# The token stage's feature map: one argument for each head with both exponentials taken from it, chunk scores of 32-row products over four PSUM banks, and another order of the turns

### What does this kernel compute?

```python
h = tok(x)                        # adaptive embedding: 4 tables, each with a projection, x sqrt(256)
h = h + attn(layernorm(h), ...)   # linear attention with a hedgehog feature map, causal by chunks
h = h + ffn(layernorm(h), ...)    # softmax attention over all tokens, with experts of nested width

def _hedgehog(x, w, b):                       # x: (b, head, n, 32)
    y = jnp.einsum('bhnd,ed->bhne', x, w) + b
    return jnp.concatenate([jnp.exp(y), jnp.exp(-y)], axis=-1)        # 64 features

q, k, v = (split(x @ W.T) for W in (Wq, Wk, Wv))
q, k = _hedgehog(q, fmq_w, fmq_b), _hedgehog(k, fmk_w, fmk_b)
def step(S, inp):                             # one chunk of tokens of every head
    qi, ki, vi = inp
    attn = jnp.where(mask, jnp.einsum('bhcd,bhed->bhce', qi, ki), 0.0)
    intra = jnp.einsum('bhce,bhev->bhcv', attn, vi)
    inter = jnp.einsum('bhcd,bhdv->bhcv', qi, S)
    return S + jnp.einsum('bhcd,bhcv->bhdv', ki, vi), intra + inter
o = o * rsqrt(mean(o * o, axis=-1) + eps) * rms_w
return o @ Wo.T
```

### What does the change do?

Wq and Wk are folded with the feature weight alone, without the negated copy, so the feature map has four products of 512 columns for a block and not eight (each of 6 matmuls); ACT makes two exponentials from each bank, one with scale 1 and one with scale -1. Positive and negative features of a head now lie in two different tiles with the same 32 partitions, so the scores of a head are the sum of two 32-row products and not one 64-row product. The scores of the four row groups go to four banks, whose rest also holds the outputs, the state update and the transposed outputs. The state is kept as block-diagonal 128 x 128 tiles, its update is 16 products of 32 columns and four additions, and the turn has a new order on PE, ACT and DVE. The scores of a chunk wait for the last chunk's state and output.

```diff
-        bank = [ctx.enter_context(nc.psum_tensor(f"tb{i}", [P, 512], F32)) for i in range(8)]
+        bank = [ctx.enter_context(nc.psum_tensor(f"tb{i}", [P, 512], F32)) for i in range(4)]
+        four = ctx.enter_context(nc.psum_tensor("four", [P, 4, 512], F32))
+        both_o_t = four[:, 0:2, 2 * P:3 * P]
+        state_ps = four[:, 2, 2 * P:3 * P]
+        by_tokens = four[:, 3, 2 * P:4 * P]
...
-        state = sb("state", [P, PAIRS, 2 * DH])
+        state = sb("state", [P, 4, P])
...
 def feature(f, j):                                   # PE
-                    w = s_wq if j < PAIRS else s_wk
-                    cols = slice(j % PAIRS * P, j % PAIRS * P + P)
+                    w = s_wq if j < 2 else s_wk
+                    cols = slice(j % 2 * P, j % 2 * P + P)
...
 def chunk_scores(n, c):                              # PE
-                        for j in range(2 * PAIRS):
+                        for j in range(4):
                             pe.wait_ge(*emptied("feature", n, j))
                     if n or c:
                         pe.wait_ge(sem("k_tok_ready"), 4 * n + c)
-                        pe.wait_ge(sem("attn_ready"), 8 * n + 2 * c)
+                        pe.wait_ge(sem("attn_ready"), 4 * n + c)
+                        pe.wait_ge(sem("o_ready"), 4 * n + c)
+                        pe.wait_ge(sem("state_ready"), 17 * b + 4 * e + c + (1 if e or c else 0))
...
-                    for h in range(H):
-                        r = slice(64 * (h % 2), 64 * (h % 2) + 64)
-                        mm = pe.matmul(bank[4 + h % 2][:, (h // 2) * P:(h // 2) * P + P],
-                                       feat_k[r, par, h // 2, cols], feat_q[r, par, h // 2, cols],
-                                       start=True, stop=True)
-                        if h >= H - 2:
-                            mm.then_inc(sem("attn_done"), 1)
+                    for m in range(2):
+                        for sign in range(2):
+                            for i in range(4):
+                                r = slice(DH * i, DH * i + DH)
+                                mm = pe.matmul(four[:, i, m * P:m * P + P], feat_k[r, par, 2 * m + sign, cols],
+                                               feat_q[r, par, 2 * m + sign, cols],
+                                               start=(sign == 0), stop=(sign == 1))
+                    mm.then_inc(sem("attn_done"), 1)
 
 def chunk_outputs(n, c):                             # PE
...
-                        out = bank[6][:, m * P:m * P + P]
-                        for i in range(2):
-                            pe.matmul(out[64 * i:64 * i + 64, :], state[:, 2 * m + i, :],
-                                      feat_q[:, par, 2 * m + i, c * P:c * P + P], start=True, stop=False)
+                        out = both_o_t[:, m, :]
+                        for sign in range(2):
+                            pe.matmul(out[:, :], state[:, 2 * m + sign, :],
+                                      feat_q[:, par, 2 * m + sign, c * P:c * P + P], start=(sign == 0), stop=False)
...
-                    for pair in range(PAIRS):
-                        for i in range(2):
-                            h = 2 * pair + i
-                            mm = pe.matmul(bank[7][64 * i:64 * i + 64, pair * DH:pair * DH + DH],
-                                           k_tok[:, c % 2, 64 * h:64 * h + 64],
-                                           v_sb[:, par, c, h * DH:h * DH + DH], start=True, stop=True)
+                    for m in range(2):
+                        for sign in range(2):
+                            for i in range(4):
+                                h, at = 4 * m + i, 2 * m + sign
+                                mm = pe.matmul(state_ps[DH * i:DH * i + DH, at * DH:at * DH + DH],
+                                               k_tok[:, c % 2, at * P + DH * i:at * P + DH * i + DH],
+                                               v_sb[:, par, c, h * DH:h * DH + DH], start=True, stop=True)
...
 def turn(n):                                         # PE, the order after the change, without its conditions
+    chunk_scores(n, 0); embeddings(n + 2); feature(n + 1, 0); chunk_outputs(n, 0); attn_normed(n - 1)
+    chunk_tokens(n, 0); attn_values(n + 1, [0]); chunk_scores(n, 1); attn_out(n - 1); chunk_outputs(n, 1)
+    tokens_in(n + 2, [0]); chunk_tokens(n, 1); tokens_in(n + 2, [1]); chunk_scores(n, 2); feature(n + 1, 1)
+    attn_values(n + 1, [1]); chunk_outputs(n, 2); second_normed(n - 1); chunk_tokens(n, 2); feature(n + 1, 2)
+    chunk_scores(n, 3); feature(n + 1, 3); queries_keys(n - 1, 0); chunk_outputs(n, 3); queries_keys(n - 1, rest)
+    chunk_tokens(n, 3); values(n - 1); first_normed(n + 2)
...
 def feature(f, j):                                   # ACT
-                    act.activation(feat[:, f % 2, j % PAIRS, :], bank_of("feature", f, j)[:, :], ACT.Exp,
-                                   bias=b[:, 0:1]).then_inc(emptied("feature", f, j)[0], 1)
+                    for sign in range(2):
+                        ins = act.activation(feat[:, f % 2, 2 * (j % 2) + sign, :], bank_of("feature", f, j)[:, :],
+                                             ACT.Exp, scale=(1.0, -1.0)[sign], bias=b[:, sign:sign + 1])
+                    ins.then_inc(emptied("feature", f, j)[0], 1)
...
 def turn(n):                                         # ACT, its end
                     if now:
                         by_token(n, 3)
-                    if new:
-                        feature(n + 1, 6)
                     if far:
                         first_norm(n + 2)
-                    if new:
-                        feature(n + 1, 7)
-                        attn_values(n + 1)
-                    if far:
                         first_normed(n + 2)
...
 def scores(n, c):                                    # DVE
-                    for g in range(2):
-                        dve.wait_ge(sem("attn_done"), 8 * n + 2 * c + g + 1)
-                        dve.tensor_tensor(attn_t[:, 4 * g:4 * g + 4, :],
-                                          bank[4 + g][:, :].rearrange("p (h c) -> p h c", h=4),
-                                          mask[:, :, :], ALU.mult).then_inc(sem("attn_ready"), 1)
+                    dve.wait_ge(sem("attn_done"), 4 * n + c + 1)
+                    for m in range(2):
+                        ins = dve.tensor_tensor(attn_t[:, 4 * m:4 * m + 4, :], four[:, :, m * P:m * P + P],
+                                                mask[:, :, :], ALU.mult)
+                    ins.then_inc(sem("attn_ready"), 1)
 
 def new_state(n, c):                                 # DVE
-                    ps = bank[7][:, 0:PAIRS * DH].rearrange("p (a b) -> p a b", a=PAIRS)
-                    dve.tensor_tensor(state[0:64, :, 0:DH], state[0:64, :, 0:DH], ps[0:64, :, :], ALU.add)
-                    dve.tensor_tensor(state[64:128, :, DH:64], state[64:128, :, DH:64],
-                                      ps[64:128, :, :], ALU.add).then_inc(sem("state_ready"), 1)
+                    ps = state_ps.rearrange("p (a b) -> p a b", a=4)
+                    for i in range(4):
+                        r = slice(DH * i, DH * i + DH)
+                        ins = dve.tensor_tensor(state[r, :, r], state[r, :, r], ps[r, :, :], ALU.add)
+                    ins.then_inc(sem("state_ready"), 1)
```

More of the change, by code:

```diff
@@ L105, in token_stage @@
         s_proj = [sb(f"s_proj{i}", [P, 3, D], F32R) for i in range(2)]
[L106 to L109, removed]
-        state = sb("state", [P, PAIRS, 2 * DH])
+        s_wq, s_wk, s_wv, s_wo, s_fq, s_fk, s_fv = (
+            [sb(f"{n}{i}", [P, KD, D], F32R) for i in range(2)]
+            for n in ("s_wq", "s_wk", "s_wv", "s_wo", "s_fq", "s_fk", "s_fv"))
+        state = sb("state", [P, 4, P])
         idx_blk = sb("idx_blk", [P, 2, 4, TB], I32)
@@ L156, in token_stage @@
                 loaded_splits.append(([x[:, :, :] for x in s_wo], wo_s[:, :, :]))
[L158 removed]
+                combined_splits = [([x[:, k, :] for x in dst], bank[2 * k + i][:, 0:D])
                                    for k in range(KD) for i, dst in enumerate((s_wq, s_wk))]
@@ L326, in bank_order @@
             order = []
+            if far:
+                order += [("emb_t", n + 2, k) for k in range(3)]
             if new:
@@ L330, in bank_order @@
                 order += [("o_nt", n - 1, k) for k in range(KD)]
-            if far:
-                order += [("emb_t", n + 2, k) for k in range(3)]
+            if new:
+                order += [("v", n + 1, 0)]
             if old:
@@ L337, in bank_order @@
             if new:
-                order += [("feature", n + 1, j) for j in (1, 2, 3)]
+                order += [("feature", n + 1, 1), ("v", n + 1, 1)]
             if old:
@@ L341, in bank_order @@
             if new:
-                order += [("feature", n + 1, j) for j in (4, 5)]
+                order += [("feature", n + 1, j) for j in (2, 3)]
             if old:
```

(108 more changed lines are left out.)

99 lines of the change are left out of this document (46 added, 53 removed).

### Where does the old version spend its time?

One profiled execution on the slowest core, in us unless ns is written; L12 is line 12 of the kernel. 1 busy time (PEld: TensorE's weight loads), 2 busy tenths in 40 slices (PEclk: granted clock), 3 DMA queues, 4 the chain that ended last, 5 costly groups with the idle time before them and its releaser, 6 DMA issues.

```text
span 1764.6 us, 30454 instructions
## 1 busy us (share of the span) xinstructions
PE 1639.2 (93%) x11520; PEld 1070.2 (61%) x11520; DVE 1236.1 (70%) x3020; ACT 907.6 (51%) x1778; POOL 1002.0 (57%) x562
## 2 busy tenths in 40 slices
PE   2699999999999999997599999999999999998997
PEld 2578877888788877875355554555545555454532
DVE  3467777777777777765498877788877888767730
ACT  2344544445444555442116666566665666655674
POOL 6734444443333330100418877988878888886885
PEclk9799999999999999996559999999999999999998
DMA  4313333233333332222636667557675575748342
GB/s 85 36 18 88 77 77 64 48 71 77 77 73 84 73 73 61 73 61 60 162 78 132 149 139 169 114 121 166 144 168 106 122 180 129 170 100 182 82 92 66
DMA packets 102657, 178.45 MB, mean 101 GB/s; under 512 B 29085, under 2 KB 63953, under 8 KB 91601
## 3 DMA queue, kind: packets, MB, share of 16 engines
q0 software_dynamic: 17712, 73.03, 22.7%
q1 hardware_dynamic: 83264, 102.66, 22.4%
q10 hardware_dynamic: 1536, 0.82, 0.2%
HBM read 66.37 MB, written 47.97 MB: 65 GB/s over the span
## 4 chain that ended last, share of the span: by engine, by line
PE 45%; DVE 2%; DMA 2%; issue 1%; ACT 1%; POOL 0%; SPq 0%; POOLq 0%; ACTq 0%; DVEq 0%
PE ab L1403 15%; PE ab L1349 13%; PE ab L1318 12%; DVE part_max L1552 2%; PE ab L1377 2%; PE ab L1361 1%; DMA ks<-scr_hi 1%; PE ab L1332 1%; ACT probs L1476 1%; DMA probs<-probs 1%; PE ab L1325 0%; DMA qs<-scr_lo 0%; POOL prob_sum L1526 0%; SPq L1229 0%; DVE res L1589 0%
## 5 line engine op out<-in xcount | busy, mean ns | idle before, releaser
L1552 DVE TENSOR_REDUCE part_max<-ab 128x1 f32<-128x512 f32 x960 | 595.1, 682 | 141.2 <-PE ab L1318 139.5
L1476 ACT ACTIVATE probs<-ab 128x512 f32<-128x512 f32 x960 | 499.5, 602 | 309.1 <-PE ab L1403 295.8
L1526 POOL TENSOR_TENSOR prob_sum<-prob_sum,probs 128x2048 f32<-128x2048 f32 x118 | 551.3, 4672 | 66.7 <-DMA probs<-probs 32.4
L122 POOL DMA_INDIRECT emb<-in_emb,idx_blk x256 | 246.0, 961 | 342.0 <-PE tb L445 235.3
L1318 PE MATMUL ab<-ks,qs 96*128 96x512 f32 x960 | 407.3, 437 | 18.5 <-DMA qs<-scr_lo 11.6
L1403 PE MATMUL ab<-qs,ks 98*128 98x512 f32 x960 | 408.0, 431 | 5.8 <-ACT probs L1476 5.8
L1403 PEld LDWEIGHTS ab<-qs,ks 98*128 98x128 f32 x960 | 182.9, 192 | 226.2 <-ACT probs L1476 121.4
L1349 PE MATMUL ab<-probs,vs 128*32 128x512 f32 x1920 | 258.2, 610 | 0.0
L1318 PEld LDWEIGHTS ab<-ks,qs 96*128 96x128 f32 x960 | 192.4, 201 | 79.5 <-DVE part_max L1552 29.0
L379 POOL TENSOR_SCALAR resid<-h,res_scale,shift 128x256 f32<-128x256 f32 x64 | 40.7, 647 | 195.5 <-DVE shift L874 195.0
L1526 POOL TENSOR_TENSOR prob_sum<-probs 128x2048 f32<-128x2048 f32 x15 | 68.6, 4571 | 55.7 <-ACT probs L1476 55.6
(11 more groups left out here) (186 smaller groups left out, 2858.4 us busy)
## 6 DMA issues: line engine op xcount, KB each, us to landing
probs<-probs POOLq DMA_DIRECT2D x59, 1024.0 KB, 7.1
ks<-scr_hi SPq DMA_DIRECT2D x70, 256.0 KB, 6.4
scr_hi<-hi SPq DMA_DIRECT2D x52, 256.0 KB, 3.4
scr_lo<-lo SPq DMA_DIRECT2D x52, 256.0 KB, 3.7
ks<-scr_lo SPq DMA_DIRECT2D x35, 256.0 KB, 6.8
vs<-scr_v SPq DMA_DIRECT2D x35, 256.0 KB, 8.2
scr_v<-v SPq DMA_DIRECT2D x16, 512.0 KB, 3.8
qs<-scr_hi SPq DMA_DIRECT2D x112, 64.0 KB, 8.4
```

Source lines behind the costliest of these rows:

```text
L122: pool.indirect_dma_start(emb[:, par, tile, ECOL[i]:ECOL[i + 1]], None, tables[i], bass.IndirectOffsetOnAxis(ap=idx_blk[:, par, i, tile:ti ...
L1476: act.activation(probs[:, kt % RING, j * 512:j * 512 + 512], score_bank[i % 3][:, :], ACT.Exp, scale=SCALE).then_inc(sem("unit_emptied"), 1)
L1526: pool.tensor_tensor(acc, other, probs[:, kt % RING, :], ALU.add)\
L1552: dve.tensor_reduce(part_max[:, r % 2, qt, j:j + 1], max_bank[i % 3][:, :], AX.X, ALU.max)\
```

### What were the times without the change?

| what | value |
|---|---|
| time, median of 3 | 1771.03 us |
| the profiled execution's own time, and its span | 1766.35 us, 1764.6 us |
| PE (TensorE matmul) busy over the span | 1639.2 us, 93% |
| DVE (VectorE) busy | 1236.1 us, 70% |
| ACT (ScalarE) busy | 907.6 us, 51% |
| POOL (GpSimd) busy | 1002.0 us, 57% |
| PE busy from 80 to 780 us, by stretches of 50 us | 48.57 to 49.44 us each |
| ACT, exponentials of the feature map, all | 128 of about 688 ns |

### Faster or slower?

New time over old: 1.0214, so slower.

The changed kernel takes 1806.03 us (median of four runs, 1803.24 to 1812.99), the kernel before on the same chip 1768.42 us: a ratio of 1.0214, with a 95% interval of 1.0172 to 1.0256. It is slower, by about 38 us. The profiled execution took 1812.99 us.

A forecast was written before the change was run, and what follows sets the result against it. TensorE was taken as the token stage's limit (49.10 of 50 us busy). Its work falls about 43 us (88 removed, 45 added), some 15 us of waits return: -28 us, near 1743 us, between 1705 and 1788 us.

The forecast's parts named there:

- TensorE's work alone: Token stage: matmuls removed (88 us) less products added (45 us) were to cut TensorE's work by about 43 us.
- The removed products: Feature map, per block: 24 fewer matmuls of 0.23 us, 5.5 us a block, 88 us in 16 blocks.
- The added products: Each of 64 chunks: scores 0.4 us more, state update 0.3 us more, state products even; 0.7 us together, 45 us in all.
- the wait at the turn's end: Last normalisation of a turn, only the values product before it on TensorE: about 1 us wait per block, some 15 us.
- VectorE's mean load: Token stage: two more state additions per chunk put 2.2 us per block on VectorE, then near 85% busy.
- VectorE's two more additions per chunk: State update: about 0.28 us each, 2.2 us per block on VectorE, given beside the expected wait of about 1 us.
- The strongest way to the other side: Scores: 32-row products overlap no better than 64-row ones, 1.16 us more per chunk, about 1790 us; slower had chance 0.18.

### Why was the prediction wrong?

The forecast was 1743 us (1705 to 1788), faster by 28 us; the kernel took 1806 us, slower by 38.

The main cause of the slowdown is that TensorE now waits at the end of each turn, and loses its clock there. In turns 1 to 13 its waits grew from 9.6 to 61.6 us, of which 52.4 us stand at the turn's end (7.4 us before). Taken without the waits, these turns take 615.3 us before, 584.8 us after, and 559.7 us in a kernel with the same products whose turns were reordered so that the clock stayed at 1.00. So the products saved about 55.6 us, the lower clock (0.94 on the mean, 0.99 before) gave back about 25.1 us, and the waits 52.0 us: 21.5 us more in these turns, from 624.9 to 646.4 us. The 25.1 us is the difference of two kernels with the same products; TensorE's busy time in them differs by as much (583.6 and 557.9 us). The last turns added 13.8 us and the stretch ahead of turn 1 added 1.7 us, which makes 37.0 us for the token stage. That waits and clock are the cause, and not something in the new products, is shown by that reordered kernel (masking earlier, embedding transposes and values where they stood before the change, GpSimd's residual later): 1736.3 us with all of the change's arithmetic, 35 us less than before the change. On TensorE's work alone the forecast was too low: 55.6 us in 13 turns are 4.3 us a turn, where it had 43 us in 16 blocks, 2.7 us each.

Point by point:

- **The removed products.** That 24 matmuls of 0.23 us fall away per block was right. That this is 88 us of the kernel's time was not: with 12 of the 24 put back unused at the turn's end, the changed kernel took 1803.4 us, the same as without within the spread of its runs. In the reordered kernel the same 12 cost 30 us.
- **The added products.** They were forecast at 0.7 us more per chunk and were about 0.25. The scores' 32 records took 1.10 us, exactly as the 16 before (forecast 0.4 more); the state update got shorter, 0.41 for 0.59 us (forecast 0.3 more); the products with the state, taken as even, cost 0.53 and 0.64 us for 0.37 each. The Trainium skill's page "TensorEngine Tiling (Array Packing)", section "Theoretical Speedup", gives a speedup of up to four times where a dimension is 32 or less, and of up to two where it is 64 or less. The trace agrees for the scores, where twice the records, of 32 rows and not 64, took the same 1.10 us.
- **The step that failed: the wait at the turn's end.** The forecast put one wait there, about 1 us per block and 15 us in all, for the normalisation on ScalarE. That wait came much as forecast, up to 1.0 us in nine of 13 turns (7.9 us). The forecast's sum has nothing for the two waits behind it: the embedding's transposes waited 34.4 us for VectorE's masking, up to 3.6 us at a time, and the first feature product waited 10.1 us for the bank that VectorE empties with the low part of the embedding. With the waits within the chunks, the growth is 4.0 us a turn (52.0 us in 13). VectorE's chain at the turn's end (squares, values, RMS scale, masking, low part: 9 us, unchanged) used to run beside two feature products, the values and both halves of the next block's values; the change left the values, the transposes of the normalised block and the first chunk's scores there and put the embedding's transposes, which need the chain's masking, right behind. VectorE's mean load, from which the forecast argued (near 85%), said nothing of this: it was busy for 37.6 of 50 us before and after. With the masking's 1.77 us taken out of the chain alone the kernel took 1781.7 us, 24 us less.
- **A term left out: the clock.** About 25 us in those turns. After a wait of 3.53 us the transposes of the embedding took 2.77 us and not 1.53, with a granted clock of 0.57 in the 4 us around them. Not all of the lost clock follows a wait: in every fourth turn, where some products have 32 rows, the clock falls ahead of the turn's end, as it did before the change (to 0.50 for some 3 us at 303 us). In the changed kernel it then stays low through the waits, from about 316 to 329 us there.
- **Another: the scores' new waits** for the last chunk's output and state. They are 9.2 us of the 61.6 us in these turns, and were at nothing in the sum. They are not what made the kernel slower than before: the reordered kernel has 8.6 us of them.
- **VectorE's two more additions per chunk** were counted as a load that helps to make the wait, and cost nothing: without two of the four the kernel took 1806.4 us.
- **The last turns.** From turn 14 to the start of the attention stage the time grew from 121.7 to 135.5 us, and TensorE's waits there from 24.5 to 38.7 us. Few products of later blocks are left in these turns, and the new waits of a chunk's scores show: 8.4 us in two waits for the last chunk's state, 3.1 us in three for its output. The reordered kernel still takes 130.4 us there. How much of the 14 us each wait makes was not tried.
- **The strongest way to the other side** was that 32-row products don't overlap better than 64-row ones. They do; the time got to that side by the waits.

The attention stage, whose code is the same, took 905.2 us in the profile after and 895.5 us before; in the experiments' profiles it took from 888 to 902 us, so that difference isn't put down to the change. The profiled execution was the slowest of the four.

### What carries over to other kernels?

Products on a bottleneck engine are also cover for the other engines' chains. Before taking them out, find the longest chain of the others between two points of the turn, here 9 us on VectorE from the last chunk's output to the next block's input, and count what is left beside it; a mean load of 75% hides such a chain. And a wait of TensorE can cost more than its length: here 52 us of added waits brought about 25 us of lower clock with them. It need not: the reordered kernel has 30.0 us of waits in the same 13 turns, most of them of 1.4 us or less, at a mean granted clock of 1.00.

### What did the runs show of the hardware that was not expected?

- Work at half clock can last long after a short wait. In the kernel with the masking early and part of the order put back, the granted clock stayed at 0.50 (1.2 GHz) for about 16 us behind a wait of 1.99 us, with TensorE busy for 4.00 of every 4.00 us. Some of the products there have 64 rows and not 128, and this kernel's two other stretches of more than 13 us also stand in turns with products of 64 or 32 rows; in its turns with 128 rows, behind waits of 2.5 to 2.9 us, the clock was back at 1.00 after some 3 to 7 us. In the kernel before, it fell to 0.50 for some 3 us with no wait at all (at 303 us, TensorE busy for 4.00 of 4.00 us on both sides), behind products of 32 rows. That the rows decide this was not tried.
- A VectorE operation of 128 x 4 elements that takes 163 ns took 1.66 us while GpSimd scaled the residual (four operations in 2.19 us). The Trainium skill's page "SBUF — State Buffer", section "SBUF: two separate sides", says that VectorE and GpSimd share a pair of ports as an exclusive lock, which also holds for a VectorE operation with two SBUF inputs against a GpSimd operation that reads SBUF. The trace agrees: the Newton steps with two inputs grew, one of the three in each round to 496 ns on the mean of 42, and one more wait on GpSimd, which moves the residual behind them with no change on VectorE, brought it back to 163 ns.
